# Adjacency rows in two staging buffers of 1024 columns instead of four of 512

### What does this kernel compute?

```python
h = jnp.maximum(_layernorm(x), 0.0)
# layer 0: two products with the attention matrix U
e = leaky_relu(h @ a[:F] + (h @ a[F:]).T, 0.2)
U = softmax(where(adj > 0, e, NEG_INF), axis=1)
feat = ...U @ h...                      # first product ("a")
x = x + ...U @ feat...                  # second product ("b")
# layers 1 to 3: products with adj or an attention over it
...
```

### What does the change do?

Each pair of 128 rows by 1024 columns comes as one transfer of 512 KB instead of two of 256 KB. `STG` keeps its size; it is seen as two buffers instead of four. The count of `rows_used` goes up once a pair instead of twice, and the next load into a buffer waits for all eight transposes of the pair two before it. The places of `early` and `late` in the queue stay the same in terms of bytes.

```diff
+        STG2 = STG[:].rearrange("p (r a) n -> p r (a n)", a=2)
...
-            def load_strip_rows(s, between, start=0, stop=16):
-                n = 0
-                for cp in range(4):
-                    for it in range(2):
-                        for c in (2 * cp, 2 * cp + 1):
-                            q = cp * 4 + it * 2 + c % 2
-                            if not start <= q < stop:
-                                continue
-
-                            if not (isinstance(s, int) and s * 16 + q < 4):
-                                sp.wait_ge(sm("rows_used"), s * 16 + (q - 3))
-                            ld(STG[:, q % 4, :], adj[bass.ds(s * SW + it * 128, 128), c * 512:(c + 1) * 512],
-                               f"rows_in{q % 4}")
-                            if n in between:
-                                between[n]()
-                            n += 1
-
-            load_strip_rows(0, {}, 0, 4)
+            def load_strip_rows(s, between, start=0, stop=8):
+                for n, r in enumerate(range(start, stop)):
+                    cp, it = r // 2, r % 2
+                    if not (isinstance(s, int) and s * 8 + r < 2):
+                        sp.wait_ge(sm("rows_used"), s * 8 + (r - 1))
+                    ld(STG2[:, r % 2, :], adj[bass.ds(s * SW + it * 128, 128), cp * 1024:(cp + 1) * 1024],
+                       f"rows_in{r % 2}")
+                    if n in between:
+                        between[n]()
+
+            load_strip_rows(0, {}, 0, 2)
...
-            load_strip_rows(0, {}, 4, 16)
+            load_strip_rows(0, {}, 2, 8)
...
-                    load_strip_rows(s + 1, {7: early, 15: late})
+                    load_strip_rows(s + 1, {3: early, 7: late})
...
-                act.wait_ge(sm("rows_used"), s * 16 + (2 * r + 2))
+                act.wait_ge(sm("rows_used"), s * 8 + (r + 1))
...
-                for cc in range(2):
-                    q = cp * 4 + it * 2 + cc
-                    pe.wait_ge(sm(f"rows_in{q % 4}"), s * 64 + 16 * (q // 4 + 1))
-                    rows = STG[:, q % 4, :].bitcast(BF16).rearrange("p (c two) -> p c two", two=2)
-                    for b in range(4):
-                        o = (cc * 4 + b) * D
-                        ins = pe.transpose(ps[r % 2][:].bitcast(BF16)[:, o:o + D], rows[:, b * D:(b + 1) * D, 1], IDB[:])
-                    ins.then_inc(sm("rows_used"), 1)
+                pe.wait_ge(sm(f"rows_in{r % 2}"), s * 64 + 16 * (r // 2 + 1))
+                rows = STG2[:, r % 2, :].bitcast(BF16).rearrange("p (c two) -> p c two", two=2)
+                for b in range(8):
+                    ins = pe.transpose(ps[r % 2][:].bitcast(BF16)[:, b * D:(b + 1) * D], rows[:, b * D:(b + 1) * D, 1], IDB[:])
+                ins.then_inc(sm("rows_used"), 1)
```

More of the change, by code:

```diff
@@ L56 @@
 SEMAPHORES = """
-x_in vec_in y_in x2_in w_in rows_in0 rows_in1 rows_in2 rows_in3 rows_used h_made f1t_made job_done x16_made
+x_in vec_in y_in x2_in w_in rows_in0 rows_in1 rows_used h_made f1t_made job_done x16_made
 h_x16_stored f1_stored r3_f1_stored r2x_stored r1y_stored f1_in0 f1_in1 masks_ready at_ready
```

### Where does the old version spend its time?

One profiled execution on the slowest core, in us unless ns is written; L12 is line 12 of the kernel. 1 busy time (PEld: TensorE's weight loads), 2 busy tenths in 40 slices (PEclk: granted clock), 3 DMA queues, 4 the chain that ended last, 5 costly groups with the idle time before them and its releaser, 6 DMA issues.

```text
span 1606.4 us, 28899 instructions
## 1 busy us (share of the span) xinstructions
PE 1343.1 (84%) x9997; PEld 958.7 (60%) x9997; DVE 1095.9 (68%) x3226; ACT 438.2 (27%) x833; POOL 50.9 (3%) x75
## 2 busy tenths in 40 slices
PE   0026188898889799999899999799999997899996
PEld 0015167777768688888644444355555555788885
DVE  5988588999999544545343344247777767999996
ACT  0054555455544222222212122122222221010010
POOL 3000000000000000000000000000000000000000
PEclk9998599999999999999999999899999997999998
DMA  7127886667666211111321111400000011011110
GB/s 231 45 79 146 185 250 197 216 207 227 208 211 204 97 43 40 49 33 50 105 74 39 39 39 39 131 14 14 13 16 13 16 65 77 27 39 37 29 40 24
DMA packets 124998, 144.94 MB, mean 90 GB/s; under 512 B 19297, under 2 KB 84881, under 8 KB 122769
## 3 DMA queue, kind: packets, MB, share of 16 engines
q1 hardware_dynamic: 100272, 135.74, 27.1%
q10 hardware_dynamic: 24672, 8.52, 2.9%
HBM read 112.47 MB, written 31.75 MB: 90 GB/s over the span
## 4 chain that ended last, share of the span: by engine, by line
issue 83%; DVE 13%; PE 1%; POOL 1%; DVEq 0%; POOLq 0%; DMA 0%; ACT 0%; SPq 0%
DVE GH L748 4%; PE ps L1577 1%; DVE GH L752 1%; DVE AT L754 1%; DVE GH L736 1%; DVE GH L757 1%; DVE T L788 1%; POOL AT L516 1%; DVE AT L554 0%; DVE WA L1092 0%; DVE WA L1095 0%; DVE GH L1006 0%; POOL MV L524 0%; POOLq L526 0%; DVE ST L1100 0%
## 5 line engine op out<-in xcount | busy, mean ns | idle before, releaser
L1577 PE MATMUL ps<-R,GH 128*128 128x264 f16 x6144 | 744.5, 281 | 17.0 <-DVE GH L757 6.0
L1577 PEld LDWEIGHTS ps<-R,GH 128*128 128x128 fp8e4 x6144 | 593.3, 99 | 117.3 <-issue 8.4
L1638 PE MATMUL ps<-R,GH 128*128 128x512 f16 x2048 | 463.0, 382 | 17.0 <-DVE GH L870 9.2
L1638 PEld LDWEIGHTS ps<-R,GH 128*128 128x128 fp8e4 x2048 | 197.1, 98 | 245.2 <-issue 21.6
L1546 PE MATMUL ps<-IDB,STG 128*128 128x128 bf16 x1024 | 91.7, 231 | 188.8 <-ACT AT L1341 110.8
L1354 ACT ACTIVATE EV<-ps 128x264 f32<-128x264 f32 (+1 forms) x256 | 100.0, 435 | 406.8 <-PE ps L1577 173.3
L1546 PEld LDWEIGHTS ps<-IDB,STG 128*128 128x128 bf16 x1024 | 69.9, 103 | 209.3 <-ACT AT L1341 116.4
L1341 ACT ACTIVATE AT<-ps 128x1024 bf16 (+1 forms) x128 | 130.5, 1022 | 139.9 <-PE ps L1546 139.8
L696 DVE TENSOR_SCALAR GH<-F1R,F2N 128x256 uint8<-128x256 f32 x512 | 148.2, 348 | 11.1 <-ACT AT L1341 11.1
L788 DVE SCALAR_TENSOR_TENSOR T<-EV 128x512 f32<-128x512 f32 x80 | 55.1, 688 | 46.9 <-ACT EV L1354 46.4
L1478 ACT ACTIVATE GH<-ps,COL 128x256 f32<-128x256 f32 x96 | 43.1, 500 | 153.3 <-PE ps L1679 153.3
(11 more groups left out here) (203 smaller groups left out, 961.4 us busy)
## 6 DMA issues: line engine op xcount, KB each, us to landing
STG<-in_adj_dram SPq DMA_DIRECT2D x256, 256.0 KB, 3.6
r_s<-AT ACTq DMA_DIRECT2D x4, 2048.0 KB, 14.5
R<-r_s SPq DMA_DIRECT2D x8, 1024.0 KB, 4.9
rb_s<-ST SPq DMA_DIRECT2D x16, 264.0 KB, 3.1
R<-rb_s SPq DMA_DIRECT2D x4, 1056.0 KB, 5.0
R<-r_s SPq DMA_DIRECT2D x4, 1056.0 KB, 8.3
F1R<-f SPq DMA_DIRECT2D x32, 128.0 KB, 3.4
r_s<-ST SPq DMA_DIRECT2D x32, 128.0 KB, 1.8
```

What stands on the lines that cost most here:

```text
L1577: ins = pe.matmul(ps[b][:, 0:RH], GHf[:, par, g, o:o + D], R3[:, jb, g * RH:(g + 1) * RH], start=jb == 0, stop=jb == T - 1, skip_group_che ...
L1638: ins = pe.matmul(ps[2 * (1 - par) + it][:], GHf[:, par, 0, o:o + D], R5[:, jb, :], start=jb == 0, stop=jb == T - 1)
```

### How fast was the old version?

| what | value |
|---|---|
| median of three runs | 1606.38 us |
| span of the profiled execution | 1606.4 us |
| TensorE busy | 1343.1 us (84%) |
| VectorE busy | 1095.9 us (68%) |
| ScalarE busy | 438.2 us (27%) |
| loads into `STG` from the adjacency | 256 of 256 KB, median 3.6 us to landing |
| transposes (L1546) | 1024, from 30.9 to 507.2 us |
| 250 to 505 us: busy TensorE, VectorE | 224.62, 233.10 us of 255 |

### What did the forecast say?

VectorE was taken to set the pace in the steady strips, with TensorE's waits there as slack; only strips 0 and 1 added time, 1606.4 + 2.4, rounded up to 1609.0 us, range 1604.5 to 1617.

### Did it help?

Run time went up by 0.77%.

The changed kernel takes 1619.4 us (median of four runs, 1618.72 to 1621.06) against 1607.41 us before (median of four runs, 1606.37 to 1608.67): a ratio of 1.0077, 95% interval 1.0062 to 1.0092, or 12 us more. The profiled execution has a span of 1616.5 us.

What follows compares the result with a forecast made beforehand.

Steps and rivals of the forecast that it cites:

- strips 0 and 1 have no slack: Masks beside the prologue's last VectorE work: eight double pairs at 0.3 us each add 2.4 us, all on the path.
- the cycle of two pairs: Between gates, load, eight transposes and hand-over take some 4.8 us against TensorE's 4.48 us, about 0.3 us more.
- a landing near 4.6 us: Slow side for the 512 KB piece: uses up the slack, adds some 0.7 us to each later strip, 1618 us.
- the waits at the gates: Steady strips, 250 to 505 us: TensorE's 30.3 us, about 2.9 us a strip, is slack that absorbs 1.2 us growth.
- taking the whole pair at once is nearly even: Behind a gate: one 0.28 us gap goes, but the first four transposes start up to 0.68 us later.
- fewer issues save nothing: SyncE's queue: halved DMA issues save nothing, as no row shows its issue rate setting a start.

### Why was the prediction wrong?

The change was forecast to cost 2.4 us, at 1609.0 us with a range of 1604.5 to 1617 us; it cost 12 us, and 1619.4 us lies outside. The main cause is the coarser hand-over between the loads and TensorE, above all that TensorE starts on a pair only when all of it has landed. With the loads left as two transfers of 256 KB a pair, and only the buffers released and taken by whole pairs, the kernel took 1614.16 us against 1605.62 us before on the same chip, ratio 1.0056 (1.0037 to 1.0075), about 9 us of the 14 us that the changed kernel lost there (ratio 1.0088). The other 5 us came with the single transfer of 512 KB: 1619.42 us.

**Right in kind, too small: strips 0 and 1 have no slack.** The prediction said that VectorE waits for the transposed adjacency there and that every delay shows, and put 2.4 us on it, the whole of its forecast. VectorE's wait there rose from 11.1 to 16.4 us, that is by 5.3 us.

**Wrong in size: the cycle of two pairs.** It was put at 4.8 us, 0.3 us above TensorE's own 4.48 us, from a landing time of 3.96 us for 512 KB. That was the start of the second of two halves, read behind one gate (a wait in SyncE's queue for VectorE's work), and it was the earliest of its kind: behind the twelve gates in the middle of a strip between 220 and 480 us the second halves started 3.96 to 5.47 us after the issue, median 4.70 us. The single transfer lands after 4.7 us (median), two pairs take 5.49 us in the stretch read (2.77 + 2.72), and the growth is 1.0 us, three times the forecast. With two transfers under the same hand-over pairs stayed 2.27 us apart. The prediction named a landing near 4.6 us as its slow side and priced it at 1618 us, yet left that outside its range. That this price is near the 1619.4 us measured is in part luck: it was put on the landing alone, and about 9 of the 14 us came without the larger transfer.

The Trainium skill, "DMA: Bandwidth & Descriptors", Anatomy of one DMA, fits a transfer issued by GpSimd as 2.0 us and bytes over 436 GB/s. By it 256 KB would take 2.6 us and 512 KB 3.2 us (an estimate). The loads here, issued by SyncE, land after 3.6 and 4.7 us in the two traces, so the second 256 KB cost 1.1 us and not 0.6 us, and the measurement decides. The Trainium skill, "DMA: Bandwidth & Descriptors", Bandwidth, advises to batch transfers to 1 MiB and more. Here, below that size, a loop that waits for the landing lost by the step from 256 to 512 KB: 1614.16 against 1619.42 us with the same hand-over.

**Wrong: the waits at the gates were taken for slack.** TensorE waited 30.3 us for pieces in the steady strips before the change, and the prediction counted 2.9 us a strip as free, since VectorE set the pace and only waited for its own chain. But TensorE had no other idle time to lose: its 224.62 us of work and these 30.3 us fill 254.92 of the 255 us from 250 to 505 us. Two paths lead on from its waits. One is ScalarE's queue: it copies the first pair behind a gate ahead of rounding the strip's features, and VectorE waits for the rounding. That wait rose from 11.1 to 15.3 us between 205 and 505 us. The other is the end of the pass: after the last transposes TensorE still has 144 matmuls of 16.40 us in all, in every kernel traced, and it reached them at 507.30 us before the change and at 519.88 us after it, while VectorE's wait after 505 us rose from 4.4 to 7.5 us. In the changed kernel, putting the rounding ahead of the copy cut VectorE's wait between 205 and 505 us to 7.3 us and gained nothing that could be measured (1617.35 us, ratio 1.0082); TensorE still reached its last matmuls late, at 516.30 us. How the loss divides between the two paths isn't shown.

**Wrong: taking the whole pair at once is nearly even.** The prediction set the gap of 0.28 us saved against a start up to 0.68 us later. With that wait alone put into the kernel before, and nothing else changed, the time was 1616.14 us against 1605.25 us, ratio 1.0059 (1.0038 to 1.0079): about 9.5 us, as much as the whole hand-over cost, and TensorE's wait for pieces between 205 and 505 us rose from 37.5 to 46.7 us. Releasing a buffer by whole pairs alone cost about 4.2 us (1608.92 us, ratio 1.0026, 1.0016 to 1.0036).

**Not contradicted: fewer issues save nothing.** There were 128 fewer loads, and the pass still ended 12.6 us later; with the same hand-over the kernel with half the loads was the slower one. What the issues cost by themselves was not measured.

Why one transfer of 512 KB with rows of 4 KB lands 1.1 us later than a piece of 256 KB (4.7 against 3.6 us) stays open; no run varied the row length at a fixed size. A third buffer of 1024 columns wasn't tried.

### What carries over to other kernels?

Where a loop is paced by load, use and release of a few buffers, count the cycle: landing, use, hand-over, divided by the buffers. Here merging pieces at the same total space lengthened the landing (3.6 to 4.7 us) and made one buffer's use eight transposes instead of four; what it saved was issues, and no row showed SyncE's issue rate setting a start. Before calling an engine's waits slack, follow what stands behind it in the in-order queues of the others, and look at the end of the stage, where the engine that waited has to finish its own work.

### What did the runs show that was not expected?

The other transfers of SyncE's queue landed later beside the larger pieces, though they kept their size. The DMA issues between 205 and 505 us, before and then after:

```profile
STG<-in_adj_dram SPq DMA_DIRECT2D x211, 256.0 KB, 3.5
rb_s<-ST SPq DMA_DIRECT2D x13, 264.0 KB, 3.3
feat_s<-ST SPq DMA_DIRECT2D x14, 128.0 KB, 3.1
XIN<-h_s SPq DMA_DIRECT2D x13, 128.0 KB, 3.2
F1R<-f SPq DMA_DIRECT2D x12, 128.0 KB, 3.6
```

```profile
STG<-in_adj_dram SPq DMA_DIRECT2D x103, 512.0 KB, 4.7
rb_s<-ST SPq DMA_DIRECT2D x13, 264.0 KB, 4.7
feat_s<-ST SPq DMA_DIRECT2D x13, 128.0 KB, 4.9
XIN<-h_s SPq DMA_DIRECT2D x13, 128.0 KB, 4.5
F1R<-f SPq DMA_DIRECT2D x12, 128.0 KB, 4.1
```

With the same bytes handed over by pairs but in transfers of 256 KB, `feat_s` landed after 3.2 us and `XIN` after 3.1 us, so it comes with the larger transfer and not with the hand-over. Why is not shown.

TensorE's granted clock was higher in the slower kernel. Two strips of the windows by strip (us, then busy time of PE, PEld, DVE, ACT and POOL, granted clock, DMA share, GB/s), before and then after:

```profile
450.00:473.09 23.09, 20.36 (x199) 16.84 (x197) 21.02 (x69) 11.77 (x21) 0.00 (x0) 0.93 0.66 210
```

```profile
458.53:482.39 23.86, 20.51 (x214) 16.76 (x212) 21.04 (x69) 12.57 (x21) 0.00 (x0) 1.00 0.68 218
```

What TensorE did ahead of one fall of the clock, in the kernel before:

```profile
454.77 0.40 PE L1546 MATMUL ps<-IDB,STG 128*128 128x128 bf16 x4 [1.78 <-DMA STG<-in_adj_dram]
455.45 0.51 PE L1546 MATMUL ps<-IDB,STG 128*128 128x128 bf16 x4 [0.29 <-DMA STG<-in_adj_dram]
...
455.83 3.50 PE L1577 MATMUL ps<-R,GH 128*128 128x264 f16 x16
```

Sixteen matmuls that take 1.96 us at the higher clock level (2.4 GHz) took 3.50 us, most of them at the lower one (1.2 GHz), after waits of 1.78 and 0.29 us at one gate. In the changed kernel, where the waiting is spread over the pairs, the clock was 1.00 in ten of the eleven strips from 227 to 482 us, and fell in the one with a wait of 2.04 us. In the kernel before it was 0.92 or 0.93 in seven of the eleven strips from 222 to 473 us. So the change's cost stands beside a gain in TensorE's clock; no run parts the two.
